# Reordering a dense row pipeline across four engines, with the negative means on ScalarE and a limit of one on the exponential

### Which function is being tuned?

```python
def _layernorm(x, axis=-1, eps=1e-05):
    m = jnp.mean(x, axis=axis, keepdims=True)
    v = jnp.var(x, axis=axis, keepdims=True)
    return (x - m) / jnp.sqrt(v + eps)

# L0: attention over the edges, then bias and ELU
out = jax.ops.segment_sum(msg, dst, num_segments=N)
out = out.reshape(N, H * C) + bias
return jax.nn.elu(out)
# L1: attention with edge features; a row without edges gets 0
# L2: one matrix per edge type, then a LayerNorm with gamma and beta
# L3: attention that also has every row's edge to itself, mean of 4 heads
ln = ln_gamma * (out - mu) * jax.lax.rsqrt(var + LN_EPS) + ln_beta
return jax.nn.relu(ln) + x

edge_index = jnp.stack([src, dst])
h = jnp.maximum(_layernorm(x, axis=-1), 0.0)
x = x + _L0_gnn_ref(h, edge_index, ...)
h = jnp.maximum(_layernorm(x, axis=-1), 0.0)
x = x + _L1_gnn_ref(h, edge_index, edge_attr_64, ...)
h = jnp.maximum(_layernorm(x, axis=-1), 0.0)
x = x + _L2_gnn_ref(h, edge_index, edge_type_8, ...)
h = jnp.maximum(_layernorm(x, axis=-1), 0.0)
x = x + _L3_gnn_ref(h, edge_index, ...)
```

### What was edited?

- `dense_act` is split. The squares of Q with their logarithm and exponential (L639 to L642, L646 to L649, L656 to L658) become `dense_act_squares`, called at the end of ACT's chunk, in stage c0 behind the ELU's two activations. In the a stages "scaled" moves up beside "turned" and "rows" takes the place of "scaled".
- `dense_dve_small` takes the two small products (L520, L524) to the start of DVE's chunk. In DVE's remaining order the statistics of X3 come before the scaling of Q, and adding the biases moves to the end.
- PE does the transposes first and then the product, in two halves: each half of Q is freed and announced by itself (`e_free`, `e_q` count halves).
- The negative means (L556) move from DVE to ACT.
- In c0 the ELU's `min(x + b, 0)` on DVE (L1534) goes. ACT takes exp(x + b) directly, and the DVE operation that joins the two takes min(exp, 1); the missing -1 is added where the new rows are made.

```diff
+    def dense_dve_small(dve, ph, c):   # at the start of the chunk
+            if ok2: ... nm2
+            if on1: ... nm3
@@ dense_dve_first
             if ok1: bn_stats u
             if ok0: bn_stats x
-            if on3: Q*r5+be3 (L541)
-            if ok0: bn_aggr x
             if ok1: bn_aggr u
+            if ok0: bn_aggr x
-            if ok0: dve.tensor_scalar(SM["nm1"]...)
             if ok1: s2
-            if on3: max, add, whole tile (L564)
             if on0: bn_stats 3
+            if on3: Q*r5+be3, a count after every second g
             if on0: bn_aggr 3
+            if on3: max, add, in two halves, each counts in e_free
             both_biases, plus_h (where DVE has them)
@@ dense_act "rows"
+                act.activation(SM["nm1"][:, d0 % 4, :], MV["x"][:, d0 % 4, :, 0], ACT.Copy, scale=-1.0).then_inc(d_nm1, 1)
...
-            if on2: squares of Q, lg5, r5
+    def dense_act_squares(act, ph, c):
+                for g in range(G):
+                    if g % 2 == 0:
+                        act.wait_ge(e_q, 2 * n2 + g // 2 + 1)
+                    last = act.activation(Q[:, g, 0:F], Q[:, g, 0:F], ACT.Square, accum_out=SM["ss5"][:, n2 % 4, g:g + 1])
+                ... lg5, r5
@@ dense_pe
+            if on1: four transposes
+            if on2:
+                te.wait_ge(e_ut, n2 + 1)
+                for h in range(2):
+                    at_least(te, e_free, 2 * n2 - 1 + h)
+                    te.matmul(Q[:, 2 * h:2 * h + 2, :], ones3[:, :], bc3[:, :], start=True, stop=False)
+                    for g in (2 * h, 2 * h + 1):
+                        last = te.matmul(Q[:, g, :], U3T[n2 % 2][:, g * P:(g + 1) * P], WW3[:, :], start=False, stop=g % 2 == 1)
+                    last.then_inc(e_q, 1)
@@ phase_a, ACT
-                    dense_act(act, ph, c, ("turned",))
+                    dense_act(act, ph, c, ("turned", "scaled"))
...
-                    dense_act(act, ph, c, ("scaled",))
+                    dense_act(act, ph, c, ("rows",))
...
-                    dense_act(act, ph, c, ("rows",))
+                    dense_act_squares(act, ph, c)
@@ phase_c, ACT
-                        act.wait_ge(zm, c + 1)
+                        act.wait_ge(ag, c + 1)
-                        act.activation(ZE[b], ZM[b], ACT.Exp).then_inc(ze, 1)
+                        act.activation(ZE[b], AG[b], ACT.Exp, bias=b0c[:, 0:1]).then_inc(ze, 1)
+                    dense_act_squares(act, ph, c)
@@ phase_c, DVE
-                dve.tensor_tensor(NEW, BK[2 + b], OLD, ALU.add)
+                dve.scalar_tensor_tensor(NEW[b], BK[2 + b], -1.0 if l == 0 else 0.0, OLD[b], ALU.add, ALU.add).then_inc(nw, 1)
-                    dve.scalar_tensor_tensor(MS[b], ZE[b], -1.0, ZR[b], ALU.add, ALU.add).then_inc(el, 1)
+                    dve.scalar_tensor_tensor(MS[b], ZE[b], 1.0, ZR[b], ALU.min, ALU.add).then_inc(el, 1)
-                        dve.tensor_scalar(ZM[b], AG[b], b0c[:, 0:1], 0.0, ALU.add, ALU.min).then_inc(zm, 1)
```

More of the change, by code:

```diff
@@ L443, in program @@
     e_ost = [lasting(f"dense_out_stored{i}") for i in range(3)]
-    (e_bn, e_m, e_l3, e_r3, e_nm3, e_u3, e_pt, e_ut, e_q, e_sq, e_l5, e_r5, e_xh, e_o, e_out) = (
+    (e_bn, e_m, e_l3, e_r3, e_nm3, e_u3, e_pt, e_ut, e_q, e_sq, e_l5, e_r5, e_xh, e_o, e_free) = (
         lasting(f"dense_{n}") for n in
         ("x3_stats", "x3_moments", "log3", "rstd3", "neg_mean3", "u3", "transposed", "evacuated", "q", "q_squares",
-         "log5", "rstd5", "x3_plus_h", "o", "out"))
+         "log5", "rstd5", "x3_plus_h", "o", "half_out"))
     QF = Q[:, :, F:2 * F]
@@ L457, in dense_sp @@
             if ok:
-                sp.wait_ge(e_out, d + 1)
+                sp.wait_ge(e_free, 2 * d + 2)
                 rows = min(CH, N - d * CH)
@@ L504, in plus_h @@
         eng.tensor_tensor(O[d % 3][:, :, :], X3[d % 4][:, :, :], U3[d % 2][:, :, :], ALU.add).then_inc(e_xh, 1)
+    def dense_dve_small(dve, ph, c):
+        for t1, t2 in steps(ph, c):
+            ok2, d2 = at(t1, 2)
+            on1, n1 = at(t2, 1)
+            if ok2:
+                dve.wait_ge(d_r2, d2 + 1)
+                dve.scalar_tensor_tensor(SM["nm2"][:, d2 % 4, :], MV["u"][:, d2 % 4, :, 0], -1.0, SM["r2"][:, d2 % 4, :],
+                                         ALU.mult, ALU.mult).then_inc(d_nm2, 1)
+            if on1:
+                dve.wait_ge(e_r3, n1 + 1)
+                dve.scalar_tensor_tensor(SM["nm3"][:, n1 % 4, :], MV["3"][:, n1 % 4, :, 0], -1.0, SM["r3"][:, n1 % 4, :],
+                                         ALU.mult, ALU.mult).then_inc(e_nm3, 1)
@@ L506, in dense_dve_first @@
     def dense_dve_first(dve, ph, c):
         for t1, t2 in steps(ph, c):
[L508 to L578, removed]
@@ new lines, in dense_dve_first @@
+            ok0, d0 = at(t1, 0)
+            ok1, d1 = at(t1, 1)
+            ok2, d2 = at(t1, 2)
+            on0, n0 = at(t2, 0)
+            on2, n2 = at(t2, 2)
+            on3, n3 = at(t2, 3)
+            if ok0 and "c0" not in BY_POOL[ph]:
+                first_bias(dve, d0)
+            if ok1:
+                dve.wait_ge(d_u, d1 + 1)
+                for g in range(G):
+                    last = dve.bn_stats(BN["u"][:, d1 % 2, g, :], UU[d1 % 4][:, g, :])
+                last.then_inc(d_bnu, 1)
@@ new lines, in dense_dve_first @@
+            if ok0:
+                dve.wait_ge(d_x1, d0 + 1)
+                for g in range(G):
+                    last = dve.bn_stats(BN["x"][:, d0 % 2, g, :], UU[d0 % 4][:, g, :])
+                last.then_inc(d_bnx, 1)
+            if ok1:
+                dve.wait_ge(d_bnu, d1 + 1)
+                for g in range(G):
+                    last = dve.bn_aggr(MV["u"][:, d1 % 4, g, :], BN["u"][:, d1 % 2, g, :])
+                last.then_inc(d_mu, 1)
+            if ok0:
+                dve.wait_ge(d_bnx, d0 + 1)
+                for g in range(G):
+                    last = dve.bn_aggr(MV["x"][:, d0 % 4, g, :], BN["x"][:, d0 % 2, g, :])
+                last.then_inc(d_mx, 1)
@@ new lines, in dense_dve_first @@
+            if ok1:
+                dve.wait_ge(d_mx, d1 + 1)
+                dve.wait_ge(d_mu, d1 + 1)
+                dve.scalar_tensor_tensor(SM["s2"][:, d1 % 4, :], MV["x"][:, d1 % 4, :, 1], EPS, MV["u"][:, d1 % 4, :, 1],
+                                         ALU.mult, ALU.add).then_inc(d_s2, 1)
+            if on0:
+                dve.wait_ge(e_ld[n0 % 4], (n0 // 4) * 16 + 16)
+                for g in range(G):
+                    last = dve.bn_stats(BN["3"][:, n0 % 2, g, :], X3[n0 % 4][:, g, :])
+                last.then_inc(e_bn, 1)
@@ new lines, in dense_dve_first @@
+            if on3:
+                dve.wait_ge(e_r5, n3 + 1)
+                for g in range(G):
+                    last = dve.scalar_tensor_tensor(QF[:, g, :], QF[:, g, :], SM["r5"][:, n3 % 4, g:g + 1],
+                                                    be3b[:, :], ALU.mult, ALU.add)
+                    if g % 2:
+                        last.then_inc(e_o, 1)
+            if on0:
+                dve.wait_ge(e_bn, n0 + 1)
+                for g in range(G):
+                    last = dve.bn_aggr(MV["3"][:, n0 % 4, g, :], BN["3"][:, n0 % 2, g, :])
+                last.then_inc(e_m, 1)
@@ new lines, in dense_dve_first @@
+            if on3:
+                dve.wait_ge(e_xh, n3 + 1)
+                o = O[n3 % 3]
+                for h in range(2):
+                    two = slice(2 * h, 2 * h + 2)
+                    dve.wait_ge(e_o, 2 * n3 + h + 1)
+                    dve.scalar_tensor_tensor(o[:, two, :], QF[:, two, :], 0.0, o[:, two, :], ALU.max, ALU.add).then_inc(e_free, 1)
+            if ok2 and "xb" not in BY_POOL[ph]:
+                both_biases(dve, d2)
+            if on2 and "xh" not in BY_POOL[ph]:
+                plus_h(dve, n2)
@@ L613, in dense_act @@
                 act.wait_ge(e_pt, n2 + 1)
-                at_least(act, e_q, n2 - 1)
+                at_least(act, e_q, 2 * n2 - 2)
                 act.activation(U3T[n2 % 2][:, :], BK[5][:, :], ACT.Copy).then_inc(e_ut, 1)
@@ L632, in dense_act @@
             if ok0:
+                act.wait_ge(d_mx, d0 + 1)
+                act.activation(SM["nm1"][:, d0 % 4, :], MV["x"][:, d0 % 4, :, 0], ACT.Copy, scale=-1.0).then_inc(d_nm1, 1)
                 act.wait_ge(d_nm1, d0 + 1)
@@ L637, in dense_act @@
                 last.then_inc(d_u, 1)
[L638 to L642, removed]
             if ok1:
@@ L645, in dense_act @@
                 act.activation(SM["lg2"][:, d1 % 4, :], SM["s2"][:, d1 % 4, :], ACT.Ln, bias=epsc[:, 1:2]).then_inc(d_l2, 1)
[L646 to L649, removed]
+            if on0:
+                act.wait_ge(e_m, n0 + 1)
+                act.activation(SM["lg3"][:, n0 % 4, :], MV["3"][:, n0 % 4, :, 1], ACT.Ln, bias=epsc[:, 0:1]).then_inc(e_l3, 1)
             if ok1:
@@ L653, in dense_act @@
             if on0:
[L654 to L659, removed]
                 act.wait_ge(e_l3, n0 + 1)
```

(33 more changed lines are left out.)

### What does the profiler show before the change?

One profiled execution on the slowest core, in us unless ns is written; L12 is line 12 of the kernel. 1 busy time (PEld: TensorE's weight loads), 2 busy tenths in 40 slices (PEclk: granted clock), 3 DMA queues, 4 the chain that ended last, 5 costly groups with the idle time before them and its releaser, 6 DMA issues. The chain is left out here.

```text
span 4446.4 us, 49551 instructions
## 1 busy us (share of the span) xinstructions
PE 3004.6 (68%) x9349; PEld 1530.8 (34%) x9349; DVE 3240.6 (73%) x11392; ACT 2354.9 (53%) x7912; POOL 2222.9 (50%) x2011
## 2 busy tenths in 40 slices
PE   1666662445554798635555566759899979929997
PEld 1333331222222333223333334434444434404443
DVE  3767775777777687777777666658999964359997
ACT  0555551555555687625555466555555656504443
POOL 1766660333333666412222455545555557608887
PEclk8777775566666899857776676669999989959998
DMA  1444442544444455435555444335555545539997
GB/s 38 135 124 130 128 126 83 151 137 137 138 140 136 137 157 147 142 98 167 160 168 164 144 130 125 120 109 157 162 162 156 165 137 172 157 120 337 339 331 242
DMA packets 659687, 690.18 MB, mean 155 GB/s; under 512 B 92763, under 2 KB 451086, under 8 KB 659381
## 3 DMA queue, kind: packets, MB, share of 16 engines
q1 hardware_dynamic: 621748, 611.43, 44.5%
q0 software_dynamic: 37632, 75.59, 6.3%
HBM read 486.12 MB, written 202.18 MB: 155 GB/s over the span
## 5 line engine op out<-in xcount | busy, mean ns | idle before, releaser
L672 PE MATMUL Q<-WW,U3T 128*128 128x256 f32 x1568 | 615.7, 561 | 0.0
L641 ACT ACTIVATE Q<-Q 128x128 f32<-128x128 f32 x784 | 207.6, 265 | 714.8 <-PE Q L672 714.8
L739 POOL DMA_INDIRECT ARENA<-T,GDST x392 | 397.4, 1014 | 267.6 <-DVE STS L858 123.9
L670 PE MATMUL Q<-bc,ones 3*128 3x512 bf16 x392 | 166.8, 518 | 501.6 <-DVE O L564 501.6
L672 PEld LDWEIGHTS Q<-WW,U3T 128*128 128x128 f32 x1568 | 420.2, 281 | 212.4 <-issue 132.8
L498 POOL TENSOR_TENSOR UU<-UU,g2b 128x512 f32<-128x512 f32 x90 | 113.9, 1266 | 738.7 <-ACT UU L619 730.2
L619 ACT ACTIVATE UU<-UU,SMnm,SMr 128x128 f32<-128x128 f32 x784 | 321.1, 482 | 80.5 <-DVE SMnm L520 80.5
L504 POOL TENSOR_TENSOR O<-X,U 128x512 f32<-128x512 f32 x189 | 241.4, 1277 | 224.9 <-ACT U L627 128.7
L627 ACT ACTIVATE U<-X,SMnm,SMr 128x128 f32<-128x128 f32 x784 | 321.1, 484 | 5.4 <-DVE SMnm L524 5.3
L635 ACT ACTIVATE UU<-UU,SMnm 128x128 f32<-128x128 f32 x784 | 249.4, 390 | 103.1 <-DVE SMnm L556 102.7
L993 PE MATMUL BK<-ARENA,CC 128*128 128x512 f32 x392 | 241.3, 701 | 89.3 <-ACT ARENA L922 89.1
(11 more groups left out here) (288 smaller groups left out, 8259.8 us busy)
## 6 DMA issues: line engine op xcount, KB each, us to landing
ARENA<-AL SPq DMA_DIRECT2D x296, 256.0 KB
ARENA<-T SPq DMA_DIRECT2D x294, 256.0 KB, 5.3
T<-ARENA SPq DMA_DIRECT2D x196, 256.0 KB, 2.9
T<-UU SPq DMA_DIRECT2D x196, 256.0 KB, 3.4
X<-T SPq DMA_DIRECT2D x196, 256.0 KB, 4.5
X<-in_x_dram SPq DMA_DIRECT2D x195, 256.0 KB
out_dram<-O SPq DMA_DIRECT2D x195, 256.0 KB, 3.3
ARENA<-AL SPq DMA_DIRECT2D x392, 64.0 KB
```

The source lines that it names most:

```text
L641: last = act.activation(Q[:, g, 0:F], Q[:, g, 0:F], ACT.Square, accum_out=SM["ss5"][:, n2 % 4, g:g + 1])
L672: last = te.matmul(Q[:, g, :], U3T[n2 % 2][:, g * P:(g + 1) * P], WW3[:, :], start=False, stop=g % 2 == 1)
L739: pool.indirect_dma_start(out=SR[b][:, g, :], out_offset=None, in_=source, in_offset=bass.IndirectOffsetOnAxis(ap=index[:, c * G + g:c * G ...
```

### How long did it take before?

| | |
|---|---|
| median of three runs | 4457.94 us |
| profiled execution, own time | 4448.22 us |
| its span | 4446.4 us |
| PE busy | 3004.6 us (68%) |
| DVE busy | 3240.6 us (73%) |
| ACT busy | 2354.9 us (53%) |
| POOL busy | 2222.9 us (50%) |
| mean granted TensorE clock | 0.792 |
| DVE waiting for ACT's r3 before L524, in all | 188.0 us, 89 times |
| DVE waiting for ACT's exp before L1507, in all | 161.9 us, 40 times |
| ACT waiting for PE's product before L641, in all | 714.8 us, 190 times |

### What was expected?

The prediction took the order of waits, with no engine full, to bound c0, c1 and a2. Terms of -120 (c0), -70 (c1), -45 (a2) and -30 (other stages) sum to -265: about 4190 us, range 4080 to 4340.

### What happened to the run time?

Change in run time: -7.5%.

The changed kernel took 4127.76 us (median of four runs, 4119.53 to 4137.81) against 4458.23 us of the kernel before: ratio 0.9255, with a 95% interval of 0.9225 to 0.9285. The span of the profiled execution went from 4446.4 to 4136.0 us.

The account below looks back on a forecast made before the run.

Parts of the forecast that it names:

- the order of waits, and no full engine: In c0, c1 and a2 VectorE is busy 484 of 651, 401 of 530, 293 of 460 us; waits bound these stages.
- c0 loses 120 us: Stage c0: falls from 14.5 us in one chunk to 10.5 to 11 us a chunk, 651 to 530 us (-120).
- ScalarE's ring: One c0 chunk, 14.5 us: VectorE frees Q, TensorE's product, ScalarE idle 4.25 us, its activations, VectorE idle 4.15 us, next chunk.
- ScalarE's own work of 10 us: In c0 after the change: ScalarE's own work estimated at 10 us, the remaining cycle of Q at 8.5 to 9.
- c1 loses 70 us: Stage c1: the same wait for the product is shorter there; 530 to 460 us (-70).
- the product overlapped by the halves: Where the change acts: the halves let product, squares and release of Q overlap; no separate size given.
- losing the negative means, 122 us, and the ELU's minimum: VectorE loses the negative means, 122 us in all, about 1.15 us each in c0, and c0's 0.49 us minimum.
- a2 loses 45 us: Stage a2: falls from 460 to 415 us (-45).
- The way to the other side: ScalarE delays a stages' chunks 1 us each, product's wait returns in c0, c1: about 4500 us; slower given 0.05.
- the other stages give 30 us: Other stages, with few steps of one stream or near full on VectorE or TensorE: another -30 us together.
- The predicted sum: Whole kernel: the stages' changes sum to -265 us, giving about 4190 us.

### Why was the prediction right, and where it was not?

The kernel went from 4458 to 4128 us; 4190 (4080 to 4340) was predicted, faster. The main cause is the order of ScalarE's instructions: in c0, c1 and r it no longer waits for TensorE's product in front of the reciprocal roots r2 and r3 and the ELU's exponential, on which VectorE's next chunk waits, and in stages a0 and a1 it scales the dense rows before it copies the turned gathered rows out of PSUM. With ScalarE's new order alone, and nothing else of the change, the kernel before takes 4138.9 us, a ratio of 0.9279 against 0.9255 for the whole. With only the squares of Q moved to the end of ScalarE's chunk in c0, c1 and r it takes 4186.15 us (0.9379). With the squares put back to their old place in the changed kernel that one takes 4632.27 us (1.0383), so the pieces do not add up: the squares' place is worth 273 us in the kernel before and 505 in the changed one.

- That the order of waits, and no full engine, bounded c0 and c1: right. VectorE was 74% and 76% busy there and is now 95% and 92%.
- That c0 loses 120 us by taking the product out of ScalarE's ring: right in its mechanism, mis-sized. c0 lost 163 us, 148 of them by the squares' move alone; ScalarE's wait for the product in one chunk fell from 4.25 to 0.90 us, and a chunk from 13.6 to 10.2 us on average, where 10.5 to 11 had been estimated. The estimate had ScalarE's own work of 10 us as the bound; ScalarE was busy 8.1 us a chunk, and what fills the chunk is VectorE, busy 9.7 of 10.2.
- That c1 loses 70 us, from 530: it lost 75, from 553 (the stage had been read 23 us too short), but as the sum of two things, so the agreement is luck. The squares' move alone took 116 us there (553 to 437), and TensorE's transposes, put ahead of the product and waiting for ScalarE's second scaling, gave 41 to 45 back; with the product in front again c1 takes 434 us and the changed kernel 4065.15. The prediction had the product overlapped by the halves and did not see this new wait.
- That VectorE also gains by losing the negative means, 122 us, and the ELU's minimum: this step failed. With both back on VectorE the changed kernel takes 4133.28 us, within the noise of 4127.76. The 1.15 us of that four-column operation was time in which it ran beside a GpSimd operation and ended with it, and another small operation now pays it: the sum over VectorE's 128x4 operations is 188 us without the negative means and 196 with them.
- That a2 loses 45 us: this step failed outright, a2 gained 20 us. The way to the other side that the prediction named, that ScalarE delays scaling, gamma and the gathered rows' copies in every a stage and the product's wait returns in c0 and c1, came true in one part only: in a2 the scaling now stands in front of the copies, and with it put back behind them in the changed kernel a2 takes 431 us instead of 476. ScalarE's new order alone lengthens a2 from 456 to 512 us. In a0 and a1 the same order gained, and c0 and c1 kept their gain.
- That the other stages give 30 us, as they have few steps or are near full: mis-sized. a0, a1 and r gave 62, 28 and 9. a0 was not near full, VectorE was busy 408 of 569 us there. The prediction left out that VectorE waited 106.9 us in a0 for the very scaling that the change moves up; with the scaling moved back in the changed kernel a0 takes 580 us and a1 465, so that order is worth 74 and 95 us there. With ScalarE's new order alone a0 went from 569 to 506 and a1 from 398 to 363 us.

The predicted sum was a loss of 265 us; the stages' lengths together lost 316 (the medians 330). The forecast was 43 us short in c0, 5 in c1 and 69 in a0, a1 and r, and 65 too much in a2. That the time lies inside the range is in part luck: had a2 gone as forecast and all else as measured, it would be about 4062 us, below the range.

Stages whose code was not touched still moved: a2 took 469 us with the squares moved in c0, c1 and r alone, against 456, with TensorE busy 326 us there against 315 for as many matmuls. Why is open, and a difference of some 13 us in one stage's length, each from one execution, is not to be explained. The granted TensorE clock rose in c0 from 0.63 to 0.72; TensorE's busy time there fell only from 322 to 307 us, 15 of the 163 us, so the clock alone does not make the gain. In c1, where it rose from 0.71 to 0.74, the busy time did not fall.

What the halves and VectorE's new order are worth apart from each other was not measured; ScalarE's order alone (4138.9) and the change with the product in front (4065.15) lie 74 us apart, and the means and the ELU make 5.5 of them.

The Trainium skill's page "SBUF — State Buffer", section "Who interferes with whom", has it that a VectorE instruction with two SBUF inputs contends with a GpSimd instruction that reads SBUF, that one in a two-port mode contends with GpSimd too, and that "Issue order, not op shape, decides who blocks." The traces agree for the products with two SBUF inputs: the product nm2 took 0.14 us alone, and 1.23 us beside a GpSimd addition begun before it. The negative means have one SBUF input; they took 0.14 or 1.19 us, and the profile does not show in which mode.

### What carries over to other kernels?

On an in-order engine, put the instruction that waits for a long producer behind everything that other engines are waiting for; the moved work costs little if its own reader comes late enough (with the squares alone moved VectorE waited for their root 13.1 us in all). Ask this for each stage by itself: the same move of ScalarE's scaling was worth 74 and 95 us in two stages of the changed kernel and cost 45 in a third, because different engines waited for what it delayed. And do not count the mean duration of a tiny operation as its price: look at its shortest instance and at what runs beside it.

### What did the runs show of the hardware?

A VectorE operation on 128x4 elements mostly took 0.14 us or about 1.2 us. In the trace of the changed kernel 80 of the 196 products nm2 (L512) took over 0.6 us, and each of them ended within 0.1 us of the end of a GpSimd operation; so did all 98 negative means over 0.6 us in the kernel before. It goes the other way too. Of GpSimd's 189 additions in L504 of the changed kernel, the 52 that began while VectorE's L591 was running took 1.67 to 1.80 us, the others 1.27 in the median: L504, begun at 1003.42 us beside VectorE's L591 (1003.14 to 1004.01), took 1.72 us and ended at 1005.14, and VectorE's L512, begun at 1003.93, ran until 1005.16. Removing the operation that seemed to be charged moved the charge to its neighbour: the mean of the 128x4 product at the start of VectorE's chunk was 295 ns with the negative means and the ELU's minimum on VectorE and 469 without them.
